# Moving the block scaling of the inner activations from GpSimd to VectorE in a fused cross-attention and MX feed-forward kernel

## The chip, the cores and the metric

The kernel runs on one core of a Trainium2 chip. The metric is the device time of one execution in microseconds (us); lower is better. The engines are TensorE (PE in the profile, with its weight loads as PEld), VectorE (DVE), ScalarE (ACT), GpSimd (POOL) and SyncE (SP), which here only issues DMAs. Each engine works through its own list of instructions in order, and the lists meet at semaphores.

## The reference

Eight batches of x (128 channels by 256 positions) go through a cross-attention block and then a feed-forward block whose activations and weights are rounded to a microscaling (MX) format. The change lies in the feed-forward block:

```python
def _quantize_mx(x, ebits, mfrac, emax_elem, max_norm):
    xb = x.reshape(shp[:-1] + (shp[-1] // BLOCK, BLOCK))          # BLOCK = 32
    amax = jnp.max(jnp.abs(xb), axis=-1, keepdims=True)
    sexp = jnp.floor(jnp.log2(jnp.where(amax == 0, 1.0, amax))) - emax_elem
    scale = jnp.exp2(jnp.clip(sexp, -SCALE_EMAX, SCALE_EMAX))
    q = _quantize_elem(xb / scale, ebits, mfrac, max_norm) * scale
...
x = x + _L0_xattn_ref(_layernorm(x), ctx_2048, mask, mask, Wq, bq, Wk, bk, Wv, bv)
# feed-forward, on the layer-normed x:
gate = _mx_linear(x, w_gate)
up = _mx_linear(x, w_up)
inter = jax.nn.silu(gate) * up                                    # 128 x 1024 per batch
return _mx_linear(inter, w_down)
```

`inter` is what the change is about: for each block of 32 values a power of two is found, the block is multiplied by its inverse ("scaled"), clamped to plus or minus 7.5 (in the kernel 7.5/64) on the way to an 8-bit float, which does the rounding, and multiplied back.

## The kernel before

The order of the work is written out by hand: five lists, one for each engine, built by loops over steps k. In steps 0 to 9 the attention of the eight batches runs, with the weights' quantisation woven in. From step 10 on (FFN_LAG = 10) the feed-forward block runs, batch b in step k = 10 + b, in four phases. This second stage holds the change. The data of one batch there pass through these hands:

- TensorE: `gate_up(b, hf)` (L1325), two halves of 512 columns into r_bank0 and r_bank1. It runs one step ahead.
- ScalarE: `silu` (L720) into sg; VectorE: `inner` (L1036), sg times the other half of the bank, into `inter`.
- VectorE: `block_max` (L954, the largest of each 32), `block_exponent` (L961) and `block_scales` (L967 the inverse scale, L969 the scale), which end with the semaphore iam_done.
- The scaling, `inter` times the inverse scale into y_s. GpSimd does it in `inner_scaled` (L576) for all 1024 columns in batches 3 to 6. In batches 0, 1, 2 and 7 (the tuple SHARED) GpSimd does the first 512 and VectorE the other 512 (L1069).
- VectorE: `inner_clamped` (L1045) into the 8-bit i_q8, one step later than the rest: step 10 + b clamps batch b - 1. It ends with iq8_done.
- GpSimd: `inner_back` (L586) multiplies back into i_q, again for batch b - 1 in step 10 + b. For the last batch VectorE takes half of it (L1051).
- TensorE: `inner_transpose` (L1338), ScalarE `copy_inner` (L727), TensorE `down` (L1351 and L1353), ScalarE `result` (L713), then the store.

In step 10 + b VectorE's list therefore reads: inner(b) twice, maximum(b), clamp(b - 1), exponent and scales(b). GpSimd's reads: scaling(b), then the multiplying back of b - 1. Between these stand, in steps 10 to 15, the last pieces of the x rows of batches 4 to 7 (L954 to L999 on VectorE, L535 to L566 on GpSimd, L682 on ScalarE).

Several of the arrays lie in buffers that the attention stage has left, and the profile names them by those: `inter` is shown as xn, y_s as cs, i_am (the maxima and scales) and i_q8 as probs, i_q and i_qt as qk_p.

Of the kernel before, what the change touches and what calls it, by code (L numbers as in the profile page):

```python
# [9 lines left out]
ALU = mybir.AluOpType  # L10
# [9 lines left out]
def bass_xattn_mx_ffn(nc, x, ctx_in, mask, wq, bq, wk, bk, wv, bv, w_gate, w_up, w_down, out):  # L20
    B, C, T = x.shape
    S = ctx_in.shape[2]
    F = w_gate.shape[0]
# [9 lines left out]
    MXB = 32  # L33
# [23 lines left out]
    with ctx:  # L57
# [3 lines left out]
        def sem(name):  # L61
            return ctx.enter_context(nc.semaphore(name))
# [63 lines left out]
        def over(buf, shape, dt=F32, at=0):  # L126

            flat = buf[:].rearrange({3: "p a b -> p (a b)", 4: "p a b c -> p (a b c)", 5: "p a b c d -> p (a b c d)",
                                     2: "p a -> p a"}[len(buf.shape)])
            n = 1  # L130
            for d in shape[1:]:
                n *= d
            if buf.dtype != F32:
                flat = flat.bitcast(F32)
            flat = flat[0:shape[0], at:at + n // {F32: 1, BF16: 2, FP8: 4}[dt]]
            if dt != F32:
                flat = flat.bitcast(dt)
            if len(shape) == 2:
                return flat
            return flat.rearrange("p (a b) -> p a b", b=shape[2])  # L140
# [18 lines left out]
        inter = over(xn, [128, 2, F])  # L159
        y_s = over(cs, [128, 2, F])  # L160
        res = over(probs, [128, 2, T])
        i_am = over(probs, [128, B * 3, F // MXB], at=2 * T).rearrange("p (b s) n -> p b s n", s=3)
# [37 lines left out]
        att_done = sem("att_done"); x2_done = sem("x2_done"); mv2_done = sem("mv2_done")  # L200
        mean2_done = sem("mean2_done"); shift2_done = sem("shift2_done"); xn2_done = sem("xn2_done")
        xam_done = sem("xam_done"); xy_done = sem("xy_done"); xq8_done = sem("xq8_done")
        iam_done = sem("iam_done"); ys_done = sem("ys_done"); last_back = sem("last_back")
        var2_done = sem("var2_done"); rstd2_done = sem("rstd2_done")
        xq_done = sem("xq_done"); xq_tr = sem("xq_tr"); xq_copied = sem("xq_copied")
        wam_done = sem("wam_done"); wy_done = sem("wy_done"); wm_done = sem("wm_done"); wq_done = sem("wq_done")
# [2 lines left out]
        iq8_done = sem("iq8_done"); iq_done = sem("iq_done"); itr_done = sem("itr_done"); itr_copied = sem("itr_copied")  # L209
# [15 lines left out]
        X_LAG = 6  # L225
        FFN_LAG = STEPS
        PHASES = 4
        SHARED = (0, 1, 2, B - 1)
        LATE = 2
        ALL_STEPS = B + FFN_LAG + 3  # L230

        def batch(k, lag, late=LATE):

            if k - lag - late == B - 1:
                return B - 1
            return k - lag if 0 <= k - lag < B - 1 else None
# [6 lines left out]
        def chunk(hs, lag):  # L243

            c = hs - lag
            if DOWN_CHUNK <= c:
                c = c - PAUSE if c >= DOWN_CHUNK + PAUSE else -1
            return c if 0 <= c < WCH else None
# [34 lines left out]
        def blocks(ap):  # L283
            return ap.rearrange("p (n k) -> p n k", k=MXB)

        def per_block(ap):
            return ap.unsqueeze(2).to_broadcast([128, ap.shape[1], MXB])
# [158 lines left out]
        def _(gp):  # L446
# [73 lines left out]
            def weight_rounded(c):  # L520

                gp.wait_ge(wm_done, c + 1)
                gp.tensor_tensor(w_y[:, c % 2, :], w_y[:, c % 2, :], w_m[:, c % 2, :], ALU.add).then_inc(pool_w, 1)  # L523
                gp.wait_ge(pool_w, 2 * c + 1)
                gp.tensor_tensor(w_y[:, c % 2, :], w_y[:, c % 2, :], w_m[:, c % 2, :],  # L525
                                 ALU.subtract).then_inc(pool_w, 1)
                gp.wait_ge(pool_w, 2 * c + 2)
                gp.tensor_tensor(blocks(w_q(c)), blocks(w_y[:, c % 2, :]), per_block(w_am[:, c, 2, :]),  # L528
                                 ALU.mult).then_inc(wq_done, 1)
# [24 lines left out]
            def rows_scaled(b):  # L554

                gp.wait_ge(xam_done, b + 1)
                gp.tensor_tensor(blocks(xn2[:, b % 2, :]), blocks(xn2[:, b % 2, :]), per_block(x_am[:, b, 1, :]),
                                 ALU.mult).then_inc(xy_done, 1)

            def rows_back(b):  # L560

                gp.wait_ge(xq8_done, b + 1)
                if b >= 2:

                    gp.wait_ge(xq_tr, b - 1)
                gp.tensor_tensor(blocks(x_q[:, b % 2, :]), blocks(x_q8[:, b % 2, :]), per_block(x_am[:, b, 2, :]),  # L566
                                 ALU.mult).then_inc(xq_done, 1)

            def inner_scaled(b):

                n = F // 2 if b in SHARED else F
                gp.wait_ge(iam_done, b + 1)
                if b >= 2:

                    gp.wait_ge(iq8_done, b - 1)
                gp.tensor_tensor(blocks(y_s[:, b % 2, 0:n]), blocks(inter[:, b % 2, 0:n]),  # L576
                                 per_block(i_am[:, b, 1, 0:n // MXB]), ALU.mult).then_inc(ys_done, 1)

            def inner_back(b):

                n = F // 2 if b == B - 1 else F
                gp.wait_ge(iq8_done, b + 1)
                if b >= 2:

                    gp.wait_ge(itr_done, b - 1)
                gp.tensor_tensor(blocks(i_q[:, b % 2, 0:n]), blocks(i_q8[:, b % 2, 0:n]),  # L586
                                 per_block(i_am[:, b, 2, 0:n // MXB]), ALU.mult).then_inc(iq_done, 1)

            for k in range(ALL_STEPS):
                for half in range(2):  # L590
                    hs = 2 * k + half
                    if chunk(hs, 5) is not None:
                        weight_rounded(chunk(hs, 5))
                    if half == 0 and batch(k, 6) is not None:
                        rows_back(batch(k, 6))
                    if half == 0 and batch(k, 4) in range(B - 1):
                        residual(batch(k, 4))
                    if half == 1 and batch(k, 5) is not None:
                        rows_scaled(batch(k, 5))
                    if half == 1 and batch(k, 4) is not None:  # L600
                        rstd2_of(batch(k, 4))
                    if half == 1 and 0 <= k - FFN_LAG < B:
                        inner_scaled(k - FFN_LAG)
                    if half == 1 and batch(k, 4, LATE - 1) == B - 1:
                        residual(B - 1)
                    if half == 1 and 0 <= k - FFN_LAG - 1 < B:
                        inner_back(k - FFN_LAG - 1)
                    if chunk(hs, 3) is not None:
                        weight_scaled(chunk(hs, 3))
# [189 lines left out]
        def _(ve):  # L799
# [4 lines left out]
            def own(name):  # L804

                s_, n_ = chains[name]
                if n_:
                    ve.wait_ge(s_, n_)

            def mark(name, ins):  # L810
                chains[name][1] += 1
                ins.then_inc(chains[name][0], 1)
# [218 lines left out]
            half = F // 2  # L1031
# [6 lines left out]

            def inner_clamped(b):
                own("inner")  # L1040
                ve.wait_ge(ys_done, b + 1)
                if b >= 2:

                    ve.wait_ge(iq_done, b - 1)
                ve.tensor_scalar(i_q8[:, b % 2, :], y_s[:, b % 2, :], ACT_MAX, -ACT_MAX, ALU.min, ALU.max,  # L1045
                                 saturate=False).then_inc(iq8_done, 1)
                if b == B - 1:

                    ve.wait_ge(iq8_done, B)
                    ve.wait_ge(itr_done, b - 1)  # L1050
                    ve.tensor_tensor(blocks(i_q[:, b % 2, half:F]), blocks(i_q8[:, b % 2, half:F]),  # L1051
                                     per_block(i_am[:, b, 2, half // MXB:F // MXB]), ALU.mult).then_inc(last_back, 1)

            def ffn(k, phase):
                b = k - FFN_LAG
                if phase < 2 and 0 <= b < B:
                    inner(b, phase)
                if phase == 2 and 0 <= b < B:
                    ve.wait_ge(inter_done, 2 * b + 2)
                    block_max("max", i_am[:, b, :, :], inter[:, b % 2, :])  # L1060
                if phase == 2 and 0 <= b - 1 < B:
                    inner_clamped(b - 1)
                if phase == 3 and 0 <= b < B:
                    block_exponent("max", i_am[:, b, :, :])
                    block_scales("max", i_am[:, b, :, :], done=iam_done)
                if phase == 3 and b in SHARED:

                    ve.wait_ge(iam_done, b + 1)
                    mark("inner", ve.tensor_tensor(blocks(y_s[:, b % 2, half:F]), blocks(inter[:, b % 2, half:F]),  # L1069
                                                   per_block(i_am[:, b, 1, half // MXB:F // MXB]), ALU.mult))  # L1070

            def copy_weight(c):
                ve.wait_ge(wtr_done, c + 1)
# [354 lines left out]
```

## Time and profile before

| | |
|---|---|
| median of 3 runs | 237.95 us (236.56 to 238.08) |
| the profiled execution's own time | 239.14 us |
| its span, first to last instruction | 237.3 us |
| busy over the span | DVE 198.5 us (84%), PE 158.4 (67%), POOL 142.1 (60%), ACT 127.2 (54%) |
| mean granted TensorE clock | 0.849 of full speed |

The profiled execution is one run; 1.8 us of its time lie outside the span. A row of the timeline gives start, duration, engine, line, operation, and the tiles written and read; what stands in brackets is the idle time of the engine just before it and what ended that. A row's end is its start plus its duration. On VectorE a row begins up to 0.1 us before the end of the one ahead when nothing is waited for. Time in which an instruction stands at the engine and cannot proceed counts as its duration.

### The profile page before, as it was taken

To read this page: it belongs to the slowest core of one execution; us is meant where nothing else is said; L and a number is where in the kernel's file an instruction comes from. 1 tells how busy PE (TensorE), PEld (TensorE's weight loads), DVE (VectorE), ACT (ScalarE), POOL (GpSimd) and SP (SyncE) were. 2 spreads that over 40 slices of the span, in tenths; PEclk is the share of its full clock that TensorE was granted. 3 is DMA by queue.
4 is the path that set the end of the run, shared out by engine and by line. 5 is a ranking of instruction groups with operands and counts; after the bars stand their busy time and mean duration, and the time that the engine had idled before them with its cause. 6 is when DMAs were issued, how large, how long until landed. Compare 5 with 4: busy or idle time off the path is not lost.

```text
span 237.3 us, 4102 instructions
## 1 busy us (share of the span) xinstructions
PE 158.4 (67%) x1368; PEld 64.3 (27%) x1368; DVE 198.5 (84%) x372; ACT 127.2 (54%) x245; POOL 142.1 (60%) x173
## 2 busy tenths in 40 slices
PE   0363326987686785884967868649784567876584
PEld 0120212433222221221322222212221124443462
DVE  7665619799999999999899989998657999899830
ACT  2432210055667796576677977747895316364132
POOL 4424810073548678677676436898944587788840
PEclk9996555579889999798599999998999759799559
DMA  4459999992727711102101112011213000000002
GB/s 140 122 121 276 231 221 210 267 250 69 204 55 188 250 40 35 41 8 47 35 25 30 30 32 47 25 29 32 50 29 72 25 0 26 0 33 33 0 25 66
DMA packets 21988, 20.27 MB, mean 85 GB/s; under 512 B 4760, under 2 KB 20656, under 8 KB 21968
## 3 DMA queue, kind: packets, MB, share of 16 engines
q1 hardware_dynamic: 20928, 19.08, 33.1%
q0 software_dynamic: 608, 0.81, 1.5%
q10 hardware_dynamic: 432, 0.13, 0.3%
q8 instruction: 11, 0.18, 0.3%
q14 instruction: 9, 0.07, 0.1%
HBM read 10.96 MB, written 2.56 MB: 57 GB/s over the span
## 4 chain that ended last, share of the span: by engine, by line
DVE 39%; PE 23%; issue 13%; SPq 6%; DMA 6%; POOL 6%; ACT 5%; ACTq 0%; POOLq 0%; DVEq 0%
DVE negmax L909 18%; PE o_bank L1276 5%; POOL qk_p L586 4%; DMA qs<-qk_p 4%; PE r_bank L1226 3%; DVE w_am L954 3%; PE s_bank L1249 2%; DMA w_raw<-in_L_xattn_Wq 2%; ACT probs L765 2%; SPq L296 2%; PE r_bank L1325 2%; DVE shift_r L926 2%; PE s_bank L1170 2%; DVE xn L1036 2%; PE o_bank L1353 1%
## 5 line engine op out<-in xcount | busy, mean ns | idle before, releaser
L909 DVE TENSOR_REDUCE negmax<-r_bank 128x4 f32<-128x1024 f32 x64 | 77.1, 1213 | 8.3 <-PE r_bank L1226 8.3
L765 ACT ACTIVATE probs<-s_bank 128x512 f32<-128x512 f32 x112 | 60.8, 595 | 21.5 <-PE s_bank L1249 21.4
L1276 PE MATMUL o_bank<-probs,v_s 128*9 128x256 f32 x512 | 42.9, 409 | 7.8 <-ACT probs L765 5.5
L1226 PE MATMUL r_bank<-ks,qs 64*128 64x256 bf16 x256 | 27.7, 300 | 9.7 <-DVE negmax L909 5.6
L1249 PE MATMUL s_bank<-qs,ks 64*128 64x256 bf16 x224 | 23.6, 291 | 9.1 <-ACT probs L765 9.0
L1325 PE MATMUL r_bank<-qk_f,x_qt 128*128 128x512 bf16 x64 | 19.1, 442 | 12.1 <-DVE xn L1036 11.3
L517 POOL TENSOR_TENSOR qk_r<-wf,w_am 128x512 f32<-128x512 f32 x12 | 13.4, 1120 | 14.9 <-DVE w_am L969 14.9
L523 POOL TENSOR_TENSOR qk_r<-qk_r 128x512 f32<-128x512 f32 x12 | 15.2, 1268 | 7.9 <-DVE qk_r L1029 7.9
L473 POOL TENSOR_TENSOR qk_r<-qk_f,qk_p 128x512 f32<-128x512 f32 x4 | 4.5, 1154 | 22.3 <-ACT qk_p L625 22.3
L720 ACT ACTIVATE sg<-r_bank 128x512 f32<-128x512 f32 x16 | 9.6, 597 | 15.3 <-PE r_bank L1325 15.3
L576 POOL TENSOR_TENSOR cs<-xn,probs 128x512 f32<-128x512 f32 (+1 forms) x8 | 13.4, 1670 | 6.6 <-DVE probs L969 6.6
L525 POOL TENSOR_TENSOR qk_r<-qk_r 128x512 f32<-128x512 f32 x12 | 15.4, 1284 | 0.9
L1226 PEld LDWEIGHTS r_bank<-ks,qs 64*128 64x128 bf16 x256 | 8.0, 97 | 28.6 <-DVE negmax L909 14.5
L586 POOL TENSOR_TENSOR qk_p<-probs 128x1024 bf16<-128x1024 fp8e4 (+1 forms) x8 | 15.0, 1870 | 0.6 <-DVE probs L1045 0.6
L639 ACT ACTIVATE v_s<-o_bank,sm_col 128x128 f32<-128x128 f32 x16 | 4.6, 368 | 19.1 <-PE o_bank L1190 19.1
L1276 PEld LDWEIGHTS o_bank<-probs,v_s 128*9 128x9 f32 x512 | 7.8, 89 | 25.7 <-ACT probs L765 14.8
L528 POOL TENSOR_TENSOR wf<-qk_r,w_am 128x512 bf16<-128x512 f32 x12 | 13.5, 1122 | 0.9
L1249 PEld LDWEIGHTS s_bank<-qs,ks 64*128 64x128 bf16 x224 | 8.3, 98 | 20.9 <-ACT probs L765 19.3
L1045 DVE TENSOR_SCALAR probs<-cs 128x1024 fp8e4<-128x1024 f32 x8 | 12.5, 1557 | 1.0 <-POOL cs L576 1.0
L1176 PE MATMUL s_bank<-xn,w_t 128*128 128x512 f32 x8 | 7.9, 1097 | 6.6 <-DVE xn L851 6.6
L1325 PEld LDWEIGHTS r_bank<-qk_f,x_qt 128*128 128x128 bf16 x64 | 6.2, 107 | 21.4 <-issue 16.9
L727 ACT ACTIVATE qk_p<-s_bank 128x1024 bf16<-128x1024 bf16 x8 | 8.2, 1024 | 6.8 <-PE s_bank L1338 6.7
(127 smaller groups left out, 326.1 us busy)
## 6 DMA issues: line engine op xcount, KB each, us to landing
ks<-qk_p SPq DMA_DIRECT2D x24, 128.0 KB, 5.3
qs<-qk_p SPq DMA_DIRECT2D x20, 128.0 KB, 2.8
att_d<-o_sb SPq DMA_DIRECT2D x32, 36.0 KB
xs<-in_x SPq DMA_DIRECT2D x4, 256.0 KB, 5.3
cs<-in_ctx SPq DMA_DIRECT2D x4, 256.0 KB, 4.8
wf<-in_L_ffn_w_gate SPq DMA_DIRECT2D x1, 1024.0 KB, 17.0
wf<-in_L_ffn_w_up SPq DMA_DIRECT2D x1, 1024.0 KB, 11.1
wf<-in_L_ffn_w_down SPq DMA_DIRECT2D x1, 1024.0 KB, 6.7
```

The costliest lines, as they stand in the source:

```text
L517: gp.tensor_tensor(blocks(w_y[:, c % 2, :]), blocks(wf[:, c, :]), per_block(w_am[:, c, 1, :]), ALU.mult).then_inc(wy_done, 1)
L523: gp.tensor_tensor(w_y[:, c % 2, :], w_y[:, c % 2, :], w_m[:, c % 2, :], ALU.add).then_inc(pool_w, 1)
L525: gp.tensor_tensor(w_y[:, c % 2, :], w_y[:, c % 2, :], w_m[:, c % 2, :], ALU.subtract).then_inc(pool_w, 1)
L528: gp.tensor_tensor(blocks(w_q(c)), blocks(w_y[:, c % 2, :]), per_block(w_am[:, c, 2, :]), ALU.mult).then_inc(wq_done, 1)
L576: gp.tensor_tensor(blocks(y_s[:, b % 2, 0:n]), blocks(inter[:, b % 2, 0:n]), per_block(i_am[:, b, 1, 0:n // MXB]), ALU.mult).then_inc(ys_d ...
L586: gp.tensor_tensor(blocks(i_q[:, b % 2, 0:n]), blocks(i_q8[:, b % 2, 0:n]), per_block(i_am[:, b, 2, 0:n // MXB]), ALU.mult).then_inc(iq_do ...
L765: act.activation(probs[:, u % PR, :, :], s_room(b, n, e).rearrange("p (i t) -> p i t", t=T), ACT.Exp, scale=1.0 / SQRT_HD).then_inc(exp_do ...
L909: ve.tensor_reduce(negmax[:, b % 2, th, :, 2 * g:2 * g + 2], r_bank[m % 2][:, :, :].rearrange("p e (i s) -> p e i s", s=S), op=ALU.max, ax ...
L1226: last = pe.matmul(r_bank[m % 2][:, e, S * i2:S * (i2 + 1)], qs[rows, 2 * h4 + i2, cols_of(b, 128, 128 * th)], ks[rows, 2 * h4 + i2, cols_ ...
L1249: last = pe.matmul(s_room(b, n, e)[:, T * i2:T * (i2 + 1)], ks[rows, 2 * h4 + i2, cols_of(b, 128, 128 * sh)], qs[rows, 2 * h4 + i2, cols_o ...
L1276: last = pe.matmul(o_bank[g // 2][32 * j:32 * j + HD + 1, T * (g % 2):T * (g % 2 + 1)], v_s[:, TH * b + sh, H2 * e + 2 * g + i2, :], probs ...
L1325: last = pe.matmul(r_bank[hf][:, i, :], x_qt[:, th, b * C:(b + 1) * C], w[:, th, 512 * hf:512 * hf + 512], start=(th == 0), stop=(th == TH ...
```

## The change

VectorE now scales all 1024 columns of every batch in one operation, at the end of its step, right behind the scales of the same batch. GpSimd's `inner_scaled` is gone with its semaphore ys_done, and so are VectorE's wait for it ahead of the clamp and GpSimd's two waits. Nothing else is edited; the multiplying back stays on GpSimd.

```diff
-        SHARED = (0, 1, 2, B - 1)
...
-            def inner_scaled(b):
-
-                n = F // 2 if b in SHARED else F
-                gp.wait_ge(iam_done, b + 1)
-                if b >= 2:
-
-                    gp.wait_ge(iq8_done, b - 1)
-                gp.tensor_tensor(blocks(y_s[:, b % 2, 0:n]), blocks(inter[:, b % 2, 0:n]),
-                                 per_block(i_am[:, b, 1, 0:n // MXB]), ALU.mult).then_inc(ys_done, 1)
...
-                    if half == 1 and 0 <= k - FFN_LAG < B:
-                        inner_scaled(k - FFN_LAG)
...
             def inner_clamped(b):
                 own("inner")
-                ve.wait_ge(ys_done, b + 1)
...
-                if phase == 3 and b in SHARED:
+                if phase == 3 and 0 <= b < B:
 
                     ve.wait_ge(iam_done, b + 1)
-                    mark("inner", ve.tensor_tensor(blocks(y_s[:, b % 2, half:F]), blocks(inter[:, b % 2, half:F]),
-                                                   per_block(i_am[:, b, 1, half // MXB:F // MXB]), ALU.mult))
+                    mark("inner", ve.tensor_tensor(blocks(y_s[:, b % 2, :]), blocks(inter[:, b % 2, :]),
+                                                   per_block(i_am[:, b, 1, :]), ALU.mult))
```

VectorE's list for one step, that of batch 6 (k = 16), before: two `inner`, the maximum, the clamp of batch 5, the exponent and the two scales.

```order
L1036 TENSOR_TENSOR xn<-sg,r_bank0 128x512
L1036 TENSOR_TENSOR xn<-sg,r_bank1 128x512
L954 TENSOR_REDUCE probs<-xn 128x32
L1045 TENSOR_SCALAR probs<-cs 128x1024
L961 TENSOR_SCALAR probs<-probs 128x32
L967 TENSOR_SCALAR probs<-probs 128x32
L969 TENSOR_SCALAR probs<-probs 128x32
```

The same step now:

```order
L1023 TENSOR_TENSOR xn<-sg,r_bank0 128x512
L1023 TENSOR_TENSOR xn<-sg,r_bank1 128x512
L941 TENSOR_REDUCE probs<-xn 128x32
L1031 TENSOR_SCALAR probs<-cs 128x1024
L948 TENSOR_SCALAR probs<-probs 128x32
L954 TENSOR_SCALAR probs<-probs 128x32
L956 TENSOR_SCALAR probs<-probs 128x32
L1055 TENSOR_TENSOR cs<-xn,probs 128x1024
```

The product into cs (y_s) has come in behind the scales, ahead of the next step's `inner`. Lines after the edit are 13 or 14 lower, so L961 of before is now L948.

GpSimd's list from step 14 to its end, before: L557 and L566 belong to the x rows of batch 7, L576 is the scaling, L586 the multiplying back.

```order
L557 TENSOR_TENSOR xn2<-xn2,x_am 128x256
L576 TENSOR_TENSOR cs<-xn,probs 128x1024
L586 TENSOR_TENSOR qk_p<-probs 128x1024
L566 TENSOR_TENSOR x_q<-x_q8,x_am 128x256
L576 TENSOR_TENSOR cs<-xn,probs 128x1024
L586 TENSOR_TENSOR qk_p<-probs 128x1024
L576 TENSOR_TENSOR cs<-xn,probs 128x1024
L586 TENSOR_TENSOR qk_p<-probs 128x1024
L576 TENSOR_TENSOR cs<-xn,probs 128x512
L586 TENSOR_TENSOR qk_p<-probs 128x1024
L586 TENSOR_TENSOR qk_p<-probs 128x512
```

The same stretch now:

```order
L556 TENSOR_TENSOR xn2<-xn2,x_am 128x256
L575 TENSOR_TENSOR qk_p<-probs 128x1024
L565 TENSOR_TENSOR x_q<-x_q8,x_am 128x256
L575 TENSOR_TENSOR qk_p<-probs 128x1024 x3
L575 TENSOR_TENSOR qk_p<-probs 128x512
```

Nothing stands ahead of the multiplying back any more but its own wait for the clamp of the same batch (iq8_done); before, it also stood behind a scaling that waited for the scales of the next batch (iam_done).

## Rows read from the trace of the kernel before

**Rows 1.** Windows: length; busy PE, PEld, DVE, ACT, POOL; clock; DMA share, GB/s
```profile
218.00:223.00 5.00, 1.09 (x9) 1.10 (x10) 4.90 (x8) 0.81 (x2) 3.91 (x3) 0.75 0.08 26
226.30:230.60 4.30, 4.26 (x26) 3.40 (x27) 1.23 (x2) 1.41 (x2) 1.55 (x1) 0.50 0.09 30
```

**Rows 2.** Timeline of VectorE, steps of batches 6 and 7
```profile
215.55 2.06 DVE L1045 TENSOR_SCALAR probs<-cs 128x1024 fp8e4<-128x1024 f32 x1
217.52 0.17 DVE L961 TENSOR_SCALAR probs<-probs 128x32 int32<-128x32 int32 x1
217.73 0.18 DVE L967 TENSOR_SCALAR probs<-probs 128x32 int32<-128x32 int32 x1
217.82 0.17 DVE L969 TENSOR_SCALAR probs<-probs 128x32 int32<-128x32 int32 x1
217.90 1.28 DVE L1036 TENSOR_TENSOR xn<-sg,r_bank 128x512 f32<-128x512 f32 x2
219.22 1.22 DVE L954 TENSOR_REDUCE probs<-xn 128x32 f32<-128x1024 f32 x1
220.35 2.05 DVE L1045 TENSOR_SCALAR probs<-cs 128x1024 fp8e4<-128x1024 f32 x1
...
222.82 0.69 DVE L1069 TENSOR_TENSOR cs<-xn,probs 128x512 f32<-128x512 f32 x1
```

**Rows 3.** Timeline of GpSimd, from the step of batch 6 to its end
```profile
215.14 1.91 POOL L586 TENSOR_TENSOR qk_p<-probs 128x1024 bf16<-128x1024 fp8e4 x1
218.07 1.91 POOL L576 TENSOR_TENSOR cs<-xn,probs 128x1024 f32<-128x1024 f32 x1 [1.02 <-DVE probs L969]
219.94 1.91 POOL L586 TENSOR_TENSOR qk_p<-probs 128x1024 bf16<-128x1024 fp8e4 x1
222.87 1.55 POOL L576 TENSOR_TENSOR cs<-xn,probs 128x512 f32<-128x512 f32 x1 [1.02 <-DVE probs L969]
224.38 1.90 POOL L586 TENSOR_TENSOR qk_p<-probs 128x1024 bf16<-128x1024 fp8e4 x1
226.91 1.55 POOL L586 TENSOR_TENSOR qk_p<-probs 128x512 bf16<-128x512 fp8e4 x1 [0.63 <-DVE probs L1045]
```

**Rows 4.** Timeline of VectorE, earlier: the clamps and some small operations
```profile
169.64 1.03 DVE L969 TENSOR_SCALAR x_am<-x_am 128x8 int32<-128x8 int32 x1
...
188.31 0.68 DVE L1045 TENSOR_SCALAR probs<-cs 128x1024 fp8e4<-128x1024 f32 x1
...
193.53 0.68 DVE L1045 TENSOR_SCALAR probs<-cs 128x1024 fp8e4<-128x1024 f32 x1
...
198.01 2.15 DVE L1045 TENSOR_SCALAR probs<-cs 128x1024 fp8e4<-128x1024 f32 x1
...
202.69 0.42 DVE L954 TENSOR_REDUCE x_am<-xn 128x8 f32<-128x256 f32 x1 [1.01 <-ACT xn L682]
...
203.95 1.83 DVE L967 TENSOR_SCALAR x_am<-x_am 128x8 int32<-128x8 int32 x1
...
206.90 0.68 DVE L1045 TENSOR_SCALAR probs<-cs 128x1024 fp8e4<-128x1024 f32 x1
...
207.88 0.29 DVE L999 TENSOR_SCALAR x_q<-xn 128x256 fp8e4<-128x256 f32 x1
...
210.53 1.84 DVE L1045 TENSOR_SCALAR probs<-cs 128x1024 fp8e4<-128x1024 f32 x1
```

**Rows 5.** Timeline of GpSimd beside the first of Rows 4
```profile
169.58 1.06 POOL L528 TENSOR_TENSOR wf<-qk_r,w_am 128x512 bf16<-128x512 f32 x1
```

**Rows 6.** Timeline of TensorE at the end
```profile
226.34 1.04 PE L1338 MATMUL s_bank<-ident_b,qk_p 128*128 128x128 bf16 x8 [0.74 <-POOL qk_p L586]
...
228.13 1.91 PE L1353 MATMUL o_bank<-qk_p 128*128 128x256 bf16 x8
229.84 1.04 PE L1338 MATMUL s_bank<-ident_b,qk_p 128*128 128x128 bf16 x8
...
231.21 1.04 PE L1353 MATMUL o_bank<-qk_p 128*128 128x256 bf16 x8
```

More of the change, by code:

```diff
@@ L202, in bass_xattn_mx_ffn @@
         xam_done = sem("xam_done"); xy_done = sem("xy_done"); xq8_done = sem("xq8_done")
-        iam_done = sem("iam_done"); ys_done = sem("ys_done"); last_back = sem("last_back")
+        iam_done = sem("iam_done"); last_back = sem("last_back")
         var2_done = sem("var2_done"); rstd2_done = sem("rstd2_done")
```

## The prediction

> **What bounds the kernel now.** The change touches only the feed-forward stage, so I read the windows of that stage first, then the timelines of its two elementwise engines side by side. Steps 0 to 9 stay as they are. In the steady part of the stage VectorE is busy 4.90 of 5.00 us, GpSimd 3.91, TensorE 1.09 and ScalarE 0.81 [rows 1]: the elementwise work sets the pace, and VectorE has hardly any idle time. But its busy time isn't all work. A clamp (L1045) takes 0.68 us in two steps and 2.05 to 2.15 us in others, for the same 128x1024 [rows 2, 4]. The long ones end 0.55 us after a GpSimd operation has ended: that of 215.55 ends at 217.61, and GpSimd's L586 beside it ends at 217.05; that of 220.35 ends at 222.40, L586 at 221.85 [rows 2, 3]. So a clamp that finds GpSimd at work stands still until GpSimd's whole instruction is over, and then does its 0.6 us. The maximum (L954, 1.22) and the gate products (L1036, 1.28 for two) run beside GpSimd's work at full pace [rows 2, 3]; clamps, the small integer operations on the scales (L967 for 1.83 us at 203.95, L969 for 1.03 at 169.64) do not [rows 4]. The product L1069 shuts GpSimd out in turn: L576 started at 222.87, 0.05 behind it, and took 1.55 us where the same 512 columns need some 1.05 (L528 has as many and took 1.06) [rows 2, 3, 5].
>
> A steady step is then a ring: the scales end (217.99), GpSimd scales (1.91) and multiplies back (1.91) in a row, the clamp held by the latter ends 0.55 later at 222.40, the exponent and scales end 0.39 later. 0.08 + 1.91 + 1.87 + 0.55 + 0.39 = 4.80, the distance of two clamps' ends (217.61 and 222.40) [rows 2, 3]. Both engines' long operations lie on it, and VectorE's 1.28 and 1.22 are hidden under GpSimd's.
>
> **The change, part by part.** Removed from GpSimd: four operations of 1024 columns at 1.91 and four of 512 at 1.05 to 1.55 [rows 3], some 13 us, with two waits. Added on VectorE: eight products of 1024 columns in place of four of 512. A half is 0.69 [rows 2]; the gate products have as many columns and take as long (two in 1.28), and the maximum over 1024 columns takes 1.22 [rows 2]. I take 1.22 for a whole product; nothing in the trace has two inputs in this form at 1024, and twice a half would be 1.38. GpSimd is left with the multiplying back, which waits only for the clamp of the same batch. That is where it now starts: 0.08 us behind the clamp's end, as the last one did (226.91 behind 226.83) [rows 3], in the midst of VectorE's run of small operations.
>
> Follow a steady step from the end of a clamp (time 0). The exponent L961 ends at +0.08, as now. L967 would start at +0.12 (217.73 against 217.61) [rows 2]. GpSimd's L586 starts at +0.08 and ends at +1.99. The nearest row is the 169.64 one: GpSimd's L528 had started at 169.58, just as L967 was beginning, and L969 behind it was held until 170.67, 0.03 after L528's end at 170.64 [rows 4, 5]. Here GpSimd is earlier by some 0.05. So L967 or at the latest L969 is held, and the scales are ready at +2.12 (+2.08 if L967 slips through). The product then goes unhindered: +2.16 to +3.38. The two gate products end at +4.58 (1.20), the maximum runs +4.62 to +5.84, the next clamp ends 0.59 later at +6.43, not held, since GpSimd has long been done. **A steady step of 6.43 instead of 4.80.** GpSimd's 1.9 us now lies beside the only work on VectorE that can't go on beside it, and VectorE's 2.5 us that can go on beside it are no longer under anything.
>
> Bounds of the hold: if GpSimd comes first it ends at +1.99; if both small ones pass and the product is caught, VectorE goes on at about +0.38 + 1.76 = +2.14 (1.76 is 1.91 less the 0.15 that lie ahead of the held part: 222.87 + 1.55 less 1.05 gives 223.37, 0.14 ahead of L1069's end). Either way within 0.1 a step.
>
> The steps, by the ends of their clamps (before: 188.99, 194.21, 200.16, 207.58, 212.37, 217.61, 222.40 [rows 2, 4]):
> - Ahead of the first clamp: one product grows by 0.53. It is partly taken up by a small product that GpSimd's half held up before. Between 0 and +0.53; I take +0.25.
> - Batch 0 to 1: 6.43 and 0.20 for L999 (0.29 alone; the next row starts 0.20 behind it [rows 2, 4]), 6.63 instead of 5.22: +1.41.
> - 1 to 2: 6.43 instead of 5.95: +0.48. The clamp there was held already (2.15) [rows 4].
> - 2 to 3: 7.42 before, with 1.01 of waiting for the normalised rows of batch 7 at 202.69 and L967 held for 1.83 [rows 4]. The 1.91 of scaling leaves GpSimd's list, but its four tiny operations for those rows are caught behind the longer VectorE product (+0.97 to +2.19), so the rows come about 1.0 later, at +3.55 instead of +2.53; L586 then ends at +4.75, the held exponent with it, scales, maximum and clamp take 2.05 more. 6.8: -0.6, and I would not be surprised by 0.5 either way.
> - 3 to 4: 6.63 instead of 4.79: +1.84. 4 to 5: 6.43 instead of 5.24: +1.19. 5 to 6: 6.43 instead of 4.79: +1.64.
>
> That is +6.2 us at the clamp of batch 6: 228.6.
>
> **The end.** Before, the last clamp waited for GpSimd's half product, which stood for 1.55 us, and was then held behind L586 until 226.28; the last multiplying back ended at 228.46, and the last transposes began at 229.84, when TensorE was through with `down` of batch 5 [rows 3, 6]. They lie 7.44 behind the clamp of batch 6. Now that clamp (time 0) is followed by L586 to +1.99, the scales to +2.12, the product to +3.38, the last clamp to +4.10, with GpSimd idle; the shared last multiplying back takes 1.63 from there as before (226.83 to 228.46): +5.73. TensorE is free at +2.05 + 3.50 = +5.55 (226.34 to 229.84 [rows 6]). So the last transposes start at +5.8 instead of +7.44: -1.6. From them to the end nothing changes: 7.5 us.
>
> **Sum**: 6.2 - 1.6 = +4.6 us on the profiled execution's 239.14 (span 237.3 to 241.9), 243.7. Set on the median of the runs, 237.95: **242.5 us**, 1.9% slower. ScalarE and TensorE don't come into it: a step's matmuls are some 4 us at the high clock and the results are needed a whole step after the banks come free.
>
> **Rivals.**
> - *GpSimd loses the draw.* If L586 asks so late that the exponent, both scales and the product all pass first, it runs under the gate products and the maximum, and nothing is held: a step is 0.42 + 1.22 + 1.20 + 0.04 + 1.22 + 0.59 = 4.69. Against 4.80 that is little, but where steps were longer it adds up: 30.4 us over the six steps where there were 33.4; with the 0.25 in front and about 0.5 won at the end, -3.2: **234.8**, faster. For it: L576 at 222.87 did stand behind a product that had begun 0.05 earlier. It decides within a tenth of a microsecond, at the start of L967. Against it: between the clamp and the product lie two waits of VectorE on itself, gaps in which a waiting GpSimd gets in; in the row at 169.64 GpSimd was just as late and still got in ahead of L969. Chance 0.08. What speaks for such a gain in general is the GPSIMD Engine Reference of the Trainium skill (section 4.1, Engine selection): GpSimd is named as about twice as slow as VectorE for an elementwise operation with two inputs. Here the ratio is 1.91 to my 1.22. By that rule alone the move is right; the page SBUF — State Buffer of the skill (section "SBUF: two separate sides") speaks against it: the port pair that the two engines share goes whole to whichever starts first, for its full instruction, which the trace agrees with (the 2.05 us clamps).
> - *A mix.* The draw is lost by GpSimd in some steps only, worth 1.7 each. With two to four of six the time is 235.7 to 239.1, no measurable difference. Chance 0.08.
> - *TensorE's clock.* It was granted 0.50 (1.2 GHz) from 226.3 to 230.6, after TensorE had stood idle for most of 218 to 222 [rows 1]; the eight `down` matmuls took 1.91 then and 1.04 for the next batch [rows 6]. Now TensorE idles some 4 us just ahead of the last batches, so it may stay low longer. Each of the last two batches would cost 0.9 us more, and a little for the matmuls ahead of them: **244.3 to 245.1**. Chance 0.12.
> - *The change doesn't do what it says*: the product can't be left out of any step, since its semaphore is gone; nil.
>
> **How the numbers follow.** The forecast as summed has 0.72. The steps' bounds (0.1 each, 0.5 for 2 to 3, 0.3 in front) make 241.3 to 243.7 of it. To hold 8 in 10 the range goes up to the clock's case and down a little into the mix: 239.6 to 245.2. About 1% (2.4 us) is what a measurement of this kernel can tell from no change. Faster by over 1%: 0.08, with the mix split; within 1%: 0.08; slower: 0.84.
>
> **What the changed profile would show.** The clamps of batches 1 to 6 at 0.68 us instead of about 2; in each of these steps L954 (L967 of before) or L956 (L969) lasting some 1.9; L575 starting 0.08 behind each clamp's end and taking 1.91; the products at 1.22; clamps 6.4 apart; VectorE near full all the same, GpSimd some 13 us less busy; the last transposes 5.8 behind the clamp of batch 6. I am wrong if the small operations stay at 0.17 and GpSimd's L575 shows some 3 us instead (the first rival), or if the product itself is slower than 1.22 for its broadcast operand.

## The result and the profile after

| | before | after |
|---|---|---|
| median | 238.01 us (4 runs, 236.56 to 239.22) | 244.93 us (4 runs, 241.85 to 245.94) |
| ratio of the paired runs | | 1.0261, 95% interval 1.021 to 1.031 |
| profiled execution, span | 239.14, 237.3 us | 241.85, 239.9 us |
| busy DVE, POOL | 198.5, 142.1 us | 204.5, 130.3 us |

Medians here are of all runs, while ratios and their intervals leave out runs more than 1.5% above the fastest of the same kernel (seven of ten in back_waits). The change costs 6.9 us by the medians. In six more runs the changed kernel had a median of 244.06 us against 238.04, ratio 1.0237 (1.017 to 1.030). The profiled execution was the fastest of its four.

VectorE's timeline of the changed kernel answers to [rows 2]; it is the step that ends with the clamp of batch 6, and the end. L948, L954 and L956 are the exponent and the two scales, L1023 the gate product, L941 the maximum, L1031 the clamp, L1055 the scaling product.

```profile
220.35 0.68 DVE L1031 TENSOR_SCALAR probs<-cs 128x1024 fp8e4<-128x1024 f32 x1
220.95 0.18 DVE L948 TENSOR_SCALAR probs<-probs 128x32 int32<-128x32 int32 x1
221.16 1.90 DVE L954 TENSOR_SCALAR probs<-probs 128x32 int32<-128x32 int32 x1
222.98 0.17 DVE L956 TENSOR_SCALAR probs<-probs 128x32 int32<-128x32 int32 x1
223.18 1.23 DVE L1055 TENSOR_TENSOR cs<-xn,probs 128x1024 f32<-128x1024 f32 x1
224.32 1.28 DVE L1023 TENSOR_TENSOR xn<-sg,r_bank 128x512 f32<-128x512 f32 x2
225.64 1.22 DVE L941 TENSOR_REDUCE probs<-xn 128x32 f32<-128x1024 f32 x1
226.77 0.68 DVE L1031 TENSOR_SCALAR probs<-cs 128x1024 fp8e4<-128x1024 f32 x1
...
230.86 0.69 DVE L1031 TENSOR_SCALAR probs<-cs 128x1024 fp8e4<-128x1024 f32 x1
```

GpSimd's timeline beside it answers to [rows 3]. In these steps all that is left is L575, the multiplying back.

```profile
221.12 1.91 POOL L575 TENSOR_TENSOR qk_p<-probs 128x1024 bf16<-128x1024 fp8e4 x1 [4.51 <-DVE probs L1031]
227.53 1.91 POOL L575 TENSOR_TENSOR qk_p<-probs 128x1024 bf16<-128x1024 fp8e4 x1 [4.51 <-DVE probs L1031]
231.63 1.55 POOL L575 TENSOR_TENSOR qk_p<-probs 128x512 bf16<-128x512 fp8e4 x1 [2.19 <-DVE probs L1031]
```

Read the two together. The clamp ends at 221.03; GpSimd starts at 221.12. L954 writes 32 numbers to a row and takes 1.90 us: it began at 221.16 and ended at 223.06, 0.03 after GpSimd. The clamp, which stood at 2.05 us there before, takes 0.68. And while VectorE does the 2.5 us that could have run beside GpSimd (L1023 and L941), GpSimd sits idle: 4.51 of each 6.42 us. The clamps end at 187.25, 193.87, 200.30, 207.99, 214.62, 221.03, 227.45 and 231.55.

To compare stages I count from the first gate product to the end of the span, since the attention stage ahead of it, whose code is the same, took between 175.2 and 179.6 us in the twelve profiles of this study. Before that count is 58.8 us (from 178.48), after 63.4 (from 176.50).

### The profile page after: what moved, and what is told of

It reads as the page before. It is cut to its first block, busy times and chain, and to the rows that moved or that the text cites. A ratio compares the mean times of both kernels' runs of the same rounds, so it can differ in the third digit from the quotient of the medians.

```text
span 239.9 us, 4087 instructions
## 1 busy us (share of the span) xinstructions
PE 157.3 (66%) x1365; PEld 63.2 (26%) x1368; DVE 204.5 (85%) x376; ACT 126.9 (53%) x245; POOL 130.3 (54%) x165
## 4 chain that ended last, share of the span: by engine, by line
DVE 51%; PE 15%; issue 13%; DMA 8%; ACT 4%; POOL 4%; SPq 3%; POOLq 1%; ACTq 0%; DVEq 0%
DVE negmax L896 20%; DVE probs L954 3%; DMA ks<-qk_p 3%; DVE xn L1023 3%; DVE w_am L941 3%; DMA xs<-in_x 3%; DMA w_raw<-in_L_xattn_Wq 2%; PE o_bank L1262 2%; PE r_bank L1212 2%; DVE probs L941 2%; DVE qk_r L1016 2%; PE s_bank L1156 2%; DVE shift_r L913 2%; PE r_bank L1311 2%; POOL qk_p L575 1%
## 5 line engine op out<-in xcount | busy, mean ns | idle before, releaser
L1262 PE MATMUL o_bank<-probs,v_s 128*9 128x256 f32 x512 | 42.1, 402 | 8.0 <-ACT probs L752 5.6
L1311 PE MATMUL r_bank<-qk_f,x_qt 128*128 128x512 bf16 x61 | 20.9, 490 | 18.2 <-DVE xn L1023 16.4
L575 POOL TENSOR_TENSOR qk_p<-probs 128x1024 bf16<-128x1024 fp8e4 (+1 forms) x8 | 14.9, 1863 | 16.8 <-DVE probs L1031 16.8
L1311 PEld LDWEIGHTS r_bank<-qk_f,x_qt 128*128 128x128 bf16 x64 | 6.7, 115 | 28.7 <-issue 22.1
L954 DVE TENSOR_SCALAR probs<-probs 128x32 int32<-128x32 int32 x8 | 11.8, 1478 | 0.3
L1023 DVE TENSOR_TENSOR xn<-sg,r_bank 128x512 f32<-128x512 f32 x16 | 10.5, 681 | 1.0 <-ACT sg L707 1.0
L714 ACT ACTIVATE qk_p<-s_bank 128x1024 bf16<-128x1024 bf16 x8 | 8.2, 1023 | 5.7 <-PE s_bank L1324 5.3
```

Source lines behind the costliest of these rows:

```text
L954: ve.tensor_scalar(ib[:, 1, :], ib[:, 0, :], -1.0, float((254 + INV_SHIFT) * ONE_EXPONENT), ALU.mult, ALU.add).then_inc(scale_inv, 1)
L1023: ve.tensor_tensor(inter[:, b % 2, 512 * hf:512 * hf + 512], sg[:, hf, :], r_bank[hf][:, 1, :], ALU.mult).then_inc(inter_done, 1)
L1262: last = pe.matmul(o_bank[g // 2][32 * j:32 * j + HD + 1, T * (g % 2):T * (g % 2 + 1)], v_s[:, TH * b + sh, H2 * e + 2 * g + i2, :], probs ...
L1311: last = pe.matmul(r_bank[hf][:, i, :], x_qt[:, th, b * C:(b + 1) * C], w[:, th, 512 * hf:512 * hf + 512], start=(th == 0), stop=(th == TH ...
```

## The experiments

**after_again: the changed kernel once more.**

> The changed kernel itself, for a second profile and a better median. Its four runs lay between 241.9 and 245.9 us, and the profiled one was the lowest. The hold theory (GpSimd's multiplying back starts 0.08 us behind each clamp and VectorE's second small operation stands still for it): clamps 6.42 to 6.43 us apart again in the undisturbed steps, each with one small operation of 1.90 us, whatever the run. If the runs differ by 2 to 3 us, that should lie in TensorE's part (its clock) or in the attention stage, not in these steps. Median 243.5 to 245.5.

Measured: 244.06 us (6 runs, 242.11 to 246.19), ratio 1.0237 (1.0171 to 1.0304). Clamps 6.63, 6.42, 7.69, 6.62, 6.43 and 6.41 us apart, against 6.62, 6.43, 7.69, 6.63, 6.41 and 6.42 in the first profile. The stage took 63.5 us; the span of 242.7 is longer than 239.9 only because it began 2.7 us later (179.22 against 176.50). So the steps repeat to 0.02 us, and the difference between these two profiles lies ahead of them.

**back_waits: the same work, one wait more.**

```diff
             def inner_back(b):
...
                 gp.wait_ge(iq8_done, b + 1)
+                gp.wait_ge(ys_done, min(b + 2, B))
...
-                    mark("inner", ve.tensor_tensor(blocks(y_s[:, b % 2, :]), blocks(inter[:, b % 2, :]),
-                                                   per_block(i_am[:, b, 1, :]), ALU.mult))
+                    ve.tensor_tensor(blocks(y_s[:, b % 2, :]), blocks(inter[:, b % 2, :]),
+                                     per_block(i_am[:, b, 1, :]), ALU.mult).then_inc(ys_done, 1)
```

(ys_done takes the place of the mark in the clamp's wait too.)

> The changed kernel with one wait more: GpSimd multiplies batch b back only when VectorE's product of batch b + 1 is done. No work is taken away. Hold theory: GpSimd's 1.91 us then lie beside the gate products and the maximum, no small operation is held, a steady step is 4.7 us instead of 6.43; five of the six steps gain 1.7 each, the end loses 1 to 2 because the multiplying back of batch 6 comes later: 236 to 238.5 us. Rival, that VectorE is simply full and the change gave it about 7 us more of work: one more wait can't help, 245 us or a little more, steps stay 6.4.

Measured: 239.28 us (10 runs, 234.75 to 241.0), ratio to the kernel before 0.9955 (0.9896 to 1.0014). By the medians of the same rounds it is 4.8 us below the changed kernel (244.06) and 1.2 above the kernel before (238.04); it is 0.8 above the forecast's upper end. Steady steps: 4.69 and 4.71 us. Its VectorE timeline, the same operations at lines one higher:

```profile
217.25 0.68 DVE L1032 TENSOR_SCALAR probs<-cs 128x1024 fp8e4<-128x1024 f32 x1
217.85 0.17 DVE L949 TENSOR_SCALAR probs<-probs 128x32 int32<-128x32 int32 x1
218.06 0.18 DVE L955 TENSOR_SCALAR probs<-probs 128x32 int32<-128x32 int32 x1
218.16 0.17 DVE L957 TENSOR_SCALAR probs<-probs 128x32 int32<-128x32 int32 x1
218.36 1.22 DVE L1056 TENSOR_TENSOR cs<-xn,probs 128x1024 f32<-128x1024 f32 x1
219.51 1.28 DVE L1024 TENSOR_TENSOR xn<-sg,r_bank 128x512 f32<-128x512 f32 x2
220.82 1.22 DVE L942 TENSOR_REDUCE probs<-xn 128x32 f32<-128x1024 f32 x1
221.96 0.68 DVE L1032 TENSOR_SCALAR probs<-cs 128x1024 fp8e4<-128x1024 f32 x1
```

And its GpSimd timeline. The multiplying back no longer starts behind the clamp but behind the product; at 219.72 the profile names TensorE's transposes, which end at 219.61, beside the product's 219.58:

```profile
215.02 1.91 POOL L576 TENSOR_TENSOR qk_p<-probs 128x1024 bf16<-128x1024 fp8e4 x1 [2.42 <-DVE cs L1056]
219.72 1.91 POOL L576 TENSOR_TENSOR qk_p<-probs 128x1024 bf16<-128x1024 fp8e4 x1 [2.79 <-PE s_bank L1325]
```

In the steady steps no small operation is held any more (0.17 to 0.18), and the same work takes 1.7 us less a step. Up to the clamp of batch 6 the stage is 7.5 us shorter (43.4 instead of 50.9). The end is 3.0 us longer (15.5 instead of 12.5), where 1 to 2 was expected: the multiplying back comes later, and the last transposes ran at TensorE's low clock (1.06 us instead of 0.62). The stage is 58.9 us instead of 63.4. A VectorE that is simply full could not gain by a wait on GpSimd, so that rival is out.

**back_on_vector: VectorE does the multiplying back too.**

```diff
-                    if half == 1 and 0 <= k - FFN_LAG - 1 < B:
-                        inner_back(k - FFN_LAG - 1)
...
+                ve.wait_ge(iq8_done, b + 1)
+                if b >= 2:
+                    ve.wait_ge(itr_done, b - 1)
+                ve.tensor_tensor(blocks(i_q[:, b % 2, :]), blocks(i_q8[:, b % 2, :]),
+                                 per_block(i_am[:, b, 2, :]), ALU.mult).then_inc(iq_done, 1)
```

> The changed kernel with the multiplying back on VectorE too, whole, right behind the clamp. GpSimd then does nothing in these steps but the x rows. VectorE gets eight operations of 1.14 us (in a row) more, less the half it had: 8.4 us more work. Hold theory: a steady step is 4.69 + 1.14 + 0.04 = 5.87 us instead of 6.43, since the 1.82 of standing still is gone: 240 to 242.5 us, faster than the changed kernel in spite of the load. Rival of the full VectorE: 252 us or more.

Measured: 240.75 us (10 runs, 238.69 to 242.36), ratio to before 1.0119 (1.0082 to 1.0157). Steps of 5.96 and 5.97, stage 61.6 us. VectorE's timeline, L1034 being the multiplying back:

```profile
217.45 0.68 DVE L1029 TENSOR_SCALAR probs<-cs 128x1024 fp8e4<-128x1024 f32 x1
218.17 1.22 DVE L1034 TENSOR_TENSOR qk_p<-probs 128x1024 bf16<-128x1024 fp8e4 x1
219.31 0.17 DVE L946 TENSOR_SCALAR probs<-probs 128x32 int32<-128x32 int32 x1
219.52 0.18 DVE L952 TENSOR_SCALAR probs<-probs 128x32 int32<-128x32 int32 x1
```

VectorE has some 9 us more work (eight operations of 1.22 in place of one of 0.69), and yet the kernel is 3.3 us faster than the changed one by the medians of the same rounds. What is shed is the time spent standing still.

**back_halves: half the held operation.** Both engines multiply back 512 columns of every batch.

```diff
-                n = F // 2 if b == B - 1 else F
+                n = F // 2
...
-                if b == B - 1:
...
+                ve.wait_ge(iq8_done, b + 1)
+                if b >= 2:
                     ve.wait_ge(itr_done, b - 1)
                     ve.tensor_tensor(blocks(i_q[:, b % 2, half:F]), blocks(i_q8[:, b % 2, half:F]),
...
-                if b == B - 1:
-                    pe.wait_ge(last_back, 1)
+                pe.wait_ge(last_back, b + 1)
```

> The changed kernel with the multiplying back split in halves between GpSimd and VectorE for every batch, as for the last one. VectorE gets seven operations of 0.61 us (in a row) more, GpSimd's held part shrinks from 1.76 to 0.9. Hold theory, with the rule that whoever has waited goes next: VectorE's half goes first (0.04 us earlier), GpSimd follows for 0.9 and VectorE's exponent stands still for it; a steady step is 4.69 + 0.65 + 0.9 = 6.2 us. If instead the hold were a fixed cost per meeting, 6.43 + 0.65 = 7.1. The profile decides.

Measured: one run, 242.16 us, stage 62.75. Steps of 6.28 and 6.29, where 6.2 (the held time scales) or 7.1 (it is a fixed cost) was expected. VectorE's timeline, L1036 being its half of the multiplying back:

```profile
214.23 0.68 DVE L1031 TENSOR_SCALAR probs<-cs 128x1024 fp8e4<-128x1024 f32 x1
214.95 0.69 DVE L1036 TENSOR_TENSOR qk_p<-probs 128x512 bf16<-128x512 fp8e4 x1
215.56 1.03 DVE L948 TENSOR_SCALAR probs<-probs 128x32 int32<-128x32 int32 x1
216.62 0.18 DVE L954 TENSOR_SCALAR probs<-probs 128x32 int32<-128x32 int32 x1
```

GpSimd's half beside it:

```profile
215.00 1.55 POOL L575 TENSOR_TENSOR qk_p<-probs 128x512 bf16<-128x512 fp8e4 x1 [2.43 <-DVE probs L1031]
```

L1036 was first by 0.05 and ran to 215.64; GpSimd waited and then did its 0.9. L948 stood directly behind L1036 on its own engine, and still GpSimd, which had waited, went first: L948 ended at 216.59, 0.04 after GpSimd's 216.55. The held time follows the length of GpSimd's operation (1.9 to 1.0), and turns alternate.

**clamp_early: the same work in an order that fits.** The clamp of batch b - 1 opens VectorE's step, ahead of the gate products, and GpSimd's multiplying back opens its own.

```diff
+                if phase == 0 and 0 <= b - 1 < B:
+                    inner_clamped(b - 1)
                 if phase < 2 and 0 <= b < B:
                     inner(b, phase)
...
-                if phase == 2 and 0 <= b - 1 < B:
-                    inner_clamped(b - 1)
```

> The changed kernel with the clamp of batch b - 1 moved to the start of VectorE's step, ahead of the two gate products, and GpSimd's multiplying back to the start of its step. The same work. Hold theory: the multiplying back starts 0.08 us behind the clamp as before, but now what follows on VectorE is what can run beside it; a steady step is 4.7 us, and the clamps come a part of a step earlier, so that nothing is lost at the end: 231 to 235 us. Rival of the full VectorE: 245 us.

Measured: 235.53 us (4 runs), ratio 0.9895 (0.9833 to 0.9956); stage 56.8 us, steady steps of 4.95, 0.25 above the forecast; the median is 0.5 above the forecast's upper end.

```profile
214.72 1.28 DVE L1023 TENSOR_TENSOR xn<-sg,r_bank 128x512 f32<-128x512 f32 x2
216.03 1.22 DVE L941 TENSOR_REDUCE probs<-xn 128x32 f32<-128x1024 f32 x1
217.28 0.18 DVE L948 TENSOR_SCALAR probs<-probs 128x32 int32<-128x32 int32 x1
...
217.80 1.23 DVE L1055 TENSOR_TENSOR cs<-xn,probs 128x1024 f32<-128x1024 f32 x1
219.06 0.69 DVE L1031 TENSOR_SCALAR probs<-cs 128x1024 fp8e4<-128x1024 f32 x1
```

GpSimd's L575 runs beside the first two rows (214.88, 1.91 us), and nothing is held. But with the clamp gone from between them, the exponent stands right behind the maximum that it reads and the clamp right behind the product: each starts 0.03 us after the other's end, where in back_waits a row began 0.07 to 0.09 before it.

> clamp_early again, unchanged, for a tighter interval against the kernel before than its first three rounds gave (0.9833 to 0.9956): 235 to 236.5 us, a ratio of 0.985 to 0.993; 2.1 us of stage less than the profiles of the kernel before say at the better clock 0.1 to 2.0.

Measured in more rounds: 236.98 us (12 runs, 235.29 to 239.13) against 237.55, ratio 0.9967 (0.9929 to 1.0004). The interval I had forecast was not met. Against the changed kernel the order gains 8.5 us by the medians of the first rounds and 7 to 8 by those of the second; that it beats the kernel before is not established: at most 0.7% by this interval.

**before_again: the kernel before, for a second profile.**

> The kernel before, for a second profile: how much of the spread between runs lies in the feed-forward stage. From the first gate product to the end it took 58.9 us; I expect 58.5 to 59.5 again, and the rest of the spread (235.7 to 240.1) in the attention stage, as with the two profiles of the changed kernel (63.4 and 63.5 us, with starts 2.7 us apart).

Measured: one run, 238.12 us, but the stage took 56.9 us, not 58.8. The clamps are the same distances apart as in the first profile to 0.02 us (5.21, 5.93, 7.43, 4.79, 5.22, 4.79). The 1.9 us lie after the last but one clamp: 222.40 to 237.3 before, 223.29 to 236.3 here. TensorE's timeline there answers to [rows 6]:

```profile
227.24 0.62 PE L1338 MATMUL s_bank<-ident_b,qk_p 128*128 128x128 bf16 x8 [1.03 <-POOL qk_p L586]
...
228.19 1.04 PE L1353 MATMUL o_bank<-qk_p 128*128 128x256 bf16 x8
229.42 0.62 PE L1338 MATMUL s_bank<-ident_b,qk_p 128*128 128x128 bf16 x8 [0.20 <-POOL qk_p L586]
```

The transposes of batches 6 and 7 and the `down` between them run at the high clock here (0.62 and 1.04 us); in the first profile these three ran at the low one (1.04 and 1.91). Windows of before_again (busy PE, PEld, DVE, ACT, POOL, then the clock) show it high from 227:

```profile
223.00:227.00 4.00, 3.21 (x18) 2.23 (x16) 2.94 (x6) 1.41 (x2) 3.23 (x2) 0.65 0.00 0
227.00:229.00 2.00, 1.76 (x18) 1.49 (x18) 1.43 (x2) 1.02 (x1) 1.37 (x2) 1.00 0.20 66
```

So the profile on which the prediction rests had an end that was 1.9 us longer than this one, and TensorE's clock is what differs in it: the last transposes came 1.3 us later behind the clamp of batch 6 (7.44 against 6.13), and from their start to the end 0.6 us more passed (7.46 against 6.88).

**rows_first: the late step.** ScalarE's normalised rows of batch 7 ahead of two copies.

```diff
                     silu(b + 1, phase - 1)
+                if phase == 2 and batch(k + 1, 5) == B - 1:
+                    normalised(B - 1)
...
-                if batch(k, 5) is not None:
+                if batch(k, 5) is not None and batch(k, 5) < B - 1:
                     normalised(batch(k, 5))
```

> The changed kernel with one ScalarE operation moved: the normalised rows of batch 7 come ahead of the copies of the result of batch 0 and of the transposed inner rows of batch 1, behind which they stood in the changed profile (ready at 203.18, started at 204.28). The same work. Theory on the step from batch 2 to 3, which took 7.69 us where 6.8 was forecast: the rows were late because ScalarE was in those copies, so the step becomes 6.7 to 6.9 and the whole 0.9 us shorter, about 243.5 us. Rival: GpSimd's held small operations alone make it late; then the step stays at 7.7.

Measured: the step from batch 2 to 3 took 6.77 us instead of 7.69, the stage 62.6 instead of 63.4; 243.58 us over 4 runs, ratio 1.0229 (1.0149 to 1.0309), in which 0.9 us can't be told. In the changed kernel ScalarE's timeline reads as follows; L669 makes the rows, L714 is the copy of the transposed inner rows, L700 that of the result.

```profile
202.91 0.38 ACT L700 ACTIVATE probs<-o_bank 128x256 f32<-128x256 f32 x1 [1.21 <-PE o_bank L1339]
203.35 1.02 ACT L714 ACTIVATE qk_p<-s_bank 128x1024 bf16<-128x1024 bf16 x1
204.28 0.59 ACT L669 ACTIVATE xn<-xs,shift,rstd 128x256 f32<-128x256 f32 x1
```

Its statistics were ready on GpSimd at 203.18:

```profile
202.99 0.19 POOL L550 TENSOR_TENSOR shift<-shift,rstd 128x1 f32<-128x1 f32 x1
```

ScalarE stood 1.21 us waiting for `down` of batch 0 (it ended at 202.88; TensorE had been granted 0.50 to 0.52 from 199 to 202), and then copied. In rows_first L669 starts at 202.02, 0.04 behind the statistics (201.98).

**interleaved: an attempt at a version that beats both.** From the kernel before: the scaling halved for every batch, the clamp between the two gate products, the multiplying back early on GpSimd, and the ScalarE move.

```diff
-        SHARED = (0, 1, 2, B - 1)
+        SHARED = tuple(range(B))
...
+                if phase == 1 and 0 <= b - 1 < B:
+                    inner_clamped(b - 1)
                 if phase < 2 and 0 <= b < B:
                     inner(b, phase)
...
-                if phase == 2 and 0 <= b - 1 < B:
-                    inner_clamped(b - 1)
```

> Built from the kernel before, as a version that might beat both: the scaling split in halves between the engines for every batch, the clamp of batch b - 1 between the two gate products, GpSimd's multiplying back right behind it, ahead of the small operations for the x rows, and the ScalarE move of rows_first. By the hold rule GpSimd's 1.9 us lie beside a gate product and the maximum, and its half of the scaling beside the other gate product. A steady step comes to 4.75 us, against 4.95 with the early clamp and the whole product on VectorE; with the step of batch 3 some 2 us less than that version: 232 to 234.5 us. Rival: the ring through GpSimd's half product costs more than it spares, steps of 5 us or more, 236 us.

Measured: 236.75 us (12 runs) against 238.9, ratio 0.9938 (0.9897 to 0.998); steady steps 4.78 and 4.79, as expected, but 6.95 and 6.96 us in two of the steps where the x rows come in, which I had not counted. There VectorE's operations for the x rows stand still for GpSimd in turn:

```profile
207.02 1.50 DVE L963 TENSOR_SCALAR x_am<-x_am 128x8 int32<-128x8 int32 x1
...
211.09 1.13 DVE L1001 TENSOR_SCALAR x_q<-xn 128x256 fp8e4<-128x256 f32 x1
```

Unhindered they take 0.17 and 0.29, so 2.17 us are lost, which is all that this step (6.96) has over a steady one. The version beats the kernel before by some 0.6%, and misses the 232 to 234.5 that I expected.

**early_rows: two gains added.**

> The early clamp and the ScalarE move of rows_first together, whole product on VectorE. By the profiles the early clamp gives a stage of 56.8 us; its step into batch 3's clamp holds 1.67 us of waiting for the normalised rows, of which the ScalarE move took 0.9 in rows_first. So 55.9 us for the stage and about 234.6 us for the kernel if the two add up; if what is late behind the rows is GpSimd's multiplying back and not ScalarE, 235.5 as without the move.

Measured: 237.23 us (12 runs), ratio 0.9968 (0.9931 to 1.0004), no faster than clamp_early2 on the same chip; 234.6 was expected. The step did become shorter (6.18 against 7.36 us), but in the profile the end took it back: 10.8 us from the last clamp's end (223.79) to the end of the span (234.6), against 8.4 in clamp_early2 (225.08 to 233.5). Window of early_rows first:

```profile
226.00:230.00 4.00, 3.44 (x14) 2.05 (x13) 0.00 (x0) 1.41 (x2) 0.00 (x0) 0.52 0.05 15
```

The same stretch of clamp_early2:

```profile
226.00:230.00 4.00, 2.67 (x22) 2.06 (x23) 0.00 (x0) 1.41 (x2) 0.71 (x1) 1.00 0.06 15
```

TensorE was granted 0.52 in the one and 1.00 in the other. What decides this in a given run I did not find out; the steps ahead differ by 1.2 us, and TensorE has 2.3 us of idle time just before the last transposes in both.

## Why the prediction was right, and where its sizes were off

*The mechanism.* The forecast was a steady step of 6.43 us in which a small operation on the scales stands still for the multiplying back. It was 6.41 to 6.43, and the one held was the inverse scale L954, for 1.90. GpSimd started 0.07 to 0.09 behind the clamp. back_waits and back_on_vector show it is the meeting of the two that costs, not the load.

*The product.* 1.22 was taken from rows of another form; it took 1.22 to 1.23. The clamps were 0.68 or 0.69 throughout. GpSimd's busy time fell by 11.8 us, where some 13 was forecast.

*The steps.* First clamp +0.24 (taken +0.25). Batch 0 to 1 6.62 (6.63), 1 to 2 6.43 (6.43), 3 to 4 6.63 (6.63), 4 to 5 6.41 and 5 to 6 6.42 (6.43 each).

*The step from 2 to 3*: forecast 6.8, measured 7.69. This is one of two terms that were mis-sized, by 0.9. I had followed the rows through GpSimd, and that part came out: GpSimd's tiny operations were caught behind the product, and the statistics were done 2.88 behind the clamp. I then let ScalarE take them at once, for rows at +3.55, and did not look at what stands ahead in ScalarE's list, two copies that wait for TensorE. The rows came at +4.57. In rows_first, with the copies behind them, they come at +3.52 and the step is 6.77, as forecast.

*The end.* The last transposes were forecast 5.8 behind the clamp of batch 6 and came at 5.79 (233.24). TensorE's timeline of the changed kernel, which also answers to [rows 6]:

```profile
229.50 1.04 PE L1324 MATMUL s_bank<-ident_b,qk_p 128*128 128x128 bf16 x8 [4.21 <-POOL qk_p L575]
...
231.28 1.72 PE L1339 MATMUL o_bank<-qk_p 128*128 128x256 bf16 x8
233.24 0.62 PE L1324 MATMUL s_bank<-ident_b,qk_p 128*128 128x128 bf16 x8 [0.23 <-POOL qk_p L575]
```

What was mis-sized is the sentence behind it, "From them to the end nothing changes: 7.5 us": it took 6.7 (233.24 to 239.9), since TensorE was back at the high clock (0.62 for these transposes instead of 1.04). That is the second term, off by 0.8. And the gain of 1.6 itself was counted from a profile in which the low clock had made the transposes late (7.44). In before_again they come 6.13 after that clamp (229.42 against 223.29), and the stretch from that clamp to the end is 13.0 instead of 14.9. The changed kernel has 12.5 in both of its profiles (227.45 to 239.9, 230.17 to 242.7). Against the slow end the change wins 2.4 us there, against the other 0.5. The clock was a rival in my text, but as something that might lengthen the changed kernel; that the profile of before might already hold such an end I did not consider.

*The sum.* Forecast +4.6. In the first pair of profiles the stage grew by just that (58.8 to 63.4), but by luck: the two errors cancel, +0.9 in the late step and -0.8 in the end. Against before_again it grew by 6.5 (56.9), which is near the +6.9 and +6.0 of the medians. Which of the two ends the kernel before has more often isn't shown by two profiles. The measured 244.93 us is 2.4 above the summed 242.5 and lies inside the range only because its upper end had been stretched to 245.2 for a longer low clock in the changed kernel. Neither of its two profiles shows that; its runs without a profile can't rule it out, as two of them had a mean clock of 0.839 and 0.832 where the profiled run had 0.907.

*The rivals.* GpSimd won the draw wherever the two met, in five of the six steps between the first clamp and that of batch 6, in both profiles (in the step from 2 to 3 it was busy with the x rows and started later). So neither the fast rival nor the mix took place. back_waits has the steady steps worked out for the fast rival, 4.69 and 4.71; its six steps together took 32.7 us where the rival's sum had 30.4.

## What to carry to other kernels

Before an operation is moved from GpSimd to VectorE, draw both lists on one time line and ask what VectorE will be doing when GpSimd's remaining work starts: here the maximum (1.22 us) and the gate products, which read one operand from PSUM (1.28 for two), ran beside it, while the clamp, the product of two SBUF arrays and the integer operations on 32 numbers a row could not. The gain or loss sat in one start time: taking 11.8 us of work off GpSimd cost 6 to 7 us, and one wait, or another place for the clamp, gave 4.8 or 8.5 us back with the same work. And a stretch at the low clock in the profile of before is not a property of the kernel: look at a second profile before a gain is counted from it.

## What the runs showed of the hardware

- A VectorE operation on 32 numbers a row stood still for the whole of a GpSimd operation: 0.18 us became 1.90 beside one of 1.91, and 1.03 where GpSimd's had 0.9 left. The Trainium skill's page SBUF — State Buffer (section "SBUF: two separate sides") has the port pair that the two engines share go to the one that starts first, for its whole instruction, while the other is fully blocked; the trace agrees.
- In back_halves turns alternate: a GpSimd operation that had waited for VectorE went ahead of the next VectorE operation although that one followed without a gap (215.64). In the meetings read here a start 0.04 to 0.05 us earlier decided who came first: GpSimd's at 221.12 ahead of L954 at 221.16, L1036 at 214.95 ahead of GpSimd's at 215.00.
- The same program's end took 13.0 us with TensorE granted 1.00 from 227.00 to 229.00 (before_again), or 14.9 where it was granted 0.50 from 226.30 to 230.60 ([rows 1]). The start of the feed-forward stage differed by 0.4 to 2.7 us between two profiles of one kernel. The steps in between, bound by VectorE and GpSimd, repeated to 0.02 us.
